# Graph attention stack: neighbour maxima over 1024 columns at once, with new step orders on all engines

### Which function is being tuned?

```python
# x (8, 1024, 256) f32, adj (8, 1024, 1024) int32
# every attention pass, here the first layer
Wh = h @ W
e_i, e_j = Wh @ a1, Wh @ a2                       # (8, 1024) each
e = leaky_relu(e_i[:, :, None] + e_j[:, None, :], 0.2)
e = where(adj == 0, MASK, e)
attention = softmax(e, axis=2)                    # needs the maximum of e_j over the neighbours of i
h_prime = elu(attention @ Wh)

# three times in the second layer
agg = attention @ x
h = layernorm(x + agg, g1[l], beta1[l])
x = layernorm(h + gelu(h @ W1[l] + b1[l]) @ W2[l] + b2[l], g2[l], beta2[l])

# the whole
x = layernorm(x + L0(x, adj)); x = layernorm(x + L1(x, adj))
x = layernorm(x + L2(x, adj)); x = layernorm(x + L3(x, adj))   # L3: softmax over axis 1
```

### What does the change do?

The maxima are taken over all 1024 columns in one instruction for each chunk: `hmax` loses its dimension of halves, the two half maxima no longer have to be joined, and the step `max` waits for both halves of the row `t_row` (in the last pass, of `s8_row`). `junk` holds 1024 columns. Where no joining with the node's own term is needed, `hmax` is used directly. All lists of `PLAN` and of `BEGIN` are replaced; the work in the other steps and in the tiles is the same. One list of each stands below; the others differ in the same way.

```diff
--- before.py
+++ after.py
...
     "slot_1": [
-        ("plain", 0, ("att0", 1), "D1.667 A1.5 G0.06"),
-        ("elu", 0, (0, 1), "D0.333"),
-        ("stats", 0, ("att0", 1), "D0.667"),
-        ("s8", 1, (0, 1), "A3.5 P1.75"),
-        ("cols", 0, (1, (4, 5)), "D3.5"),
-        ("cols", 0, (1, (6, 7)), "D5.25"),
-        ("split", 0, (1, 1), "D5.5"),
-        ("split", 0, (1, 0), "D5.75"),
-        ("rows", 0, (1, 0), "A9.25 P6.4"),
-        ("rows", 0, (1, 1), "A9.5 P6.8"),
-        ("grab", 1, ("att", 0, 0), "D7.5 A7.5"),
-        ("s8", 0, (1, 0), "A9.75 P8.5"),
+        ("split", 0, (1, 0), "D1.333"),
+        ("cols", 0, (1, (4, 5)), "D1.667"),
+        ("cols", 0, (1, (6, 7)), "D2.5"),
+        ("rows", 0, (1, 1), "A5.5 P3.5"),
+        ("split", 0, (1, 1), "D4.5"),
+        ("t", 0, (1, 1), "A9.667 P6.6"),
+        ("rows", 0, (1, 0), "A7.667 P6.8"),
+        ("grab", 1, ("att", 0, 0), "D7.5 A7.333"),
+        ("t", 0, (1, 0), "A9.333 P7.75"),
         ("elu", 1, (0, 0), "D9.5"),
-        ("plain", 1, ("att0", 0), "D12.2 A12.25 G10.06"),
-        ("t", 0, (1, 0), "A11.5 P10.667"),
-        ("stats", 1, ("att0", 0), "D11.5"),
-        ("max", 0, (1, 0, (6, 7)), "D12.4"),
-        ("t", 0, (1, 1), "A12.5 P12.5"),
-        ("max", 0, (1, 0, (0, 1)), "D12.6"),
-        ("s8", 0, (1, 1), "A12.75 P12.75"),
-        ("max", 0, (1, 0, (2, 3)), "D12.8"),
-        ("max", 0, (1, 0, (4, 5)), "D13.2"),
-        ("max", 0, (1, 1, (2, 3)), "D13.4"),
-        ("max", 0, (1, 1, (4, 5)), "D13.6"),
-        ("max", 0, (1, 1, (0, 1)), "D13.8"),
-        ("rr", 0, (1,), "A14.333 P14.167"),
-        ("max", 0, (1, 1, (6, 7)), "D14.2"),
-        ("row_term", 0, (1,), "D14.4"),
-        ("diag", 1, (), "D14.6"),
-        ("grab", 1, ("att", 0, 1), "D14.8 A14.667"),
+        ("max", 0, (1, (2, 3)), "D10.25"),
+        ("s8", 0, (1, 1), "A10.333 P10.4"),
+        ("max", 0, (1, (4, 5)), "D10.5"),
+        ("s8", 0, (1, 0), "A10.667 P10.6"),
+        ("max", 0, (1, (0, 1)), "D10.75"),
+        ("plain", 1, ("att0", 0), "D14.333 A14.667 G11.06"),
+        ("stats", 1, ("att0", 0), "D12.5"),
+        ("max", 0, (1, (6, 7)), "D13.333"),
+        ("rr", 0, (1,), "A14.333 P13.5"),
+        ("row_term", 0, (1,), "D13.667"),
+        ("diag", 1, (), "D14.667"),
     ],
 
...
 BEGIN = {
-    "slot_1": "-1.273 -1.182 -0.5 0.333 0.667 1.25 1.5 4.5 5.5 6.2 6.6 7.333 7.667 10.333 11.5 12.25",
+    "slot_1": "-1.333 -1.25 -1.083 0.5 1.333 1.667 2.5 4.5 5.5 6.2 6.4 7.25 7.5 10.2 10.8 12.5",
...
         ph, pl = sb("ph", [P, FFN_RING, HALF], F16), sb("pl", [P, FFN_RING, HALF], F16)
         adj_sb = sb("adj_sb", [P, 2, N], I32)
         t_row = sb("t_row", [P, N], F32)
-        junk = sb("junk", [P, 2, HALF], BF16)
+        junk = sb("junk", [P, 2, N], BF16)
         e1, e2 = sb("e1", [P, HC, D], F32), sb("e2", [P, HC, D], F32)
         xt = sb("xt", [P, RING, HALF], F32)
         p32 = sb("p32", [P, RING, HALF], F32)
@@ -843,7 +782,7 @@
         sp = sb("sp", [P, NC, 6], BF16)
         spr = sb("spr", [P, NC, FLAG + 1], BF16)
         rows = sb("rows", [6, N], BF16)
-        hmax = sb("hmax", [P, 2, NC], F32)
+        hmax = sb("hmax", [P, NC], F32)
         cmax, clk, cterm, resr = (sb(n, [P, NC], F32) for n in ("cmax", "clk", "cterm", "resr"))
         rinv = sb("rinv", [P, NC], F32)
         bst = sb("bst", [P, HC, 6], F32)
@@ -1594,7 +1533,7 @@
                     def split_bias(l):
                         dve.wait_ge(const_loaded, CONSTANTS)
                         catch_up()
-                        whole, part = junk[:, 0, :].bitcast(F32), junk[:, 1, 0:D]
+                        whole, part = junk[:, 0, 0:HALF].bitcast(F32), junk[:, 1, 0:D]
                         link(dve.tensor_scalar(whole, lnc[:, l, 2, :], WSCALE, None, ALU.mult))
                         for k in range(3):
                             r = slice(32 * k, 32 * k + 1)
@@ -1603,20 +1542,20 @@
                             if k < 2:
                                 link(dve.tensor_tensor(whole, whole, part, ALU.subtract))
 
-                    def maximum(g, a, half, chunks):
-
-
-                        if a == 5:
-                            dve.wait_ge(s8_made, at(s8_made, "s8", g, a, half))
-                        else:
-                            dve.wait_ge(t_made, at(t_made, "t", g, a, half))
+                    def maximum(g, a, chunks):
+
+
+                        for half in range(2):
+                            if a == 5:
+                                dve.wait_ge(s8_made, at(s8_made, "s8", g, a, half))
+                            else:
+                                dve.wait_ge(t_made, at(t_made, "t", g, a, half))
                         if a == 0:
                             dve.wait_ge(mask_made, at(mask_made, "mask", g, chunks[-1]))
                         m = u8((mask if a < 5 else maskT)[g % 2])
                         for c in chunks:
-                            col = c * N + half * HALF
-                            lag(dve.tensor_tensor_reduce(junk[:, c % 2, :], t_row[:, half * HALF:(half + 1) * HALF], m[:, col:col + HALF],
-                                                         1.0, -3e38, ALU.subtract, ALU.max, hmax[:, half, c:c + 1]))
+                            lag(dve.tensor_tensor_reduce(junk[:, c % 2, :], t_row[:, :], m[:, c * N:(c + 1) * N],
+                                                         1.0, -3e38, ALU.subtract, ALU.max, hmax[:, c:c + 1]))
 
                     def split_row_term():
                         link(dve.tensor_copy(spr[:, :, 1], cterm[:, :]))
@@ -1635,14 +1574,15 @@
                             split_row_term()
                             return
                         catch_up()
-                        link(dve.tensor_tensor(cmax[:, :], hmax[:, 0, :], hmax[:, 1, :], ALU.max))
+                        top = hmax
                         if a == 4 or a == 0:
-                            dve.tensor_scalar(flags, cmax[:, :].unsqueeze(2).broadcast_to([P, NC, 2]), -0.5, None, ALU.is_le)
+                            dve.tensor_scalar(flags, hmax[:, :].unsqueeze(2).broadcast_to([P, NC, 2]), -0.5, None, ALU.is_le)
                         else:
                             dve.memset(flags, 0.0)
-                            link(dve.scalar_tensor_tensor(out=cmax[:, :], in0=st[G][:, 1, :], scalar=TINY, in1=cmax[:, :],
+                            link(dve.scalar_tensor_tensor(out=cmax[:, :], in0=st[G][:, 1, :], scalar=TINY, in1=hmax[:, :],
                                                           op0=ALU.mult, op1=ALU.max))
-                        link(dve.scalar_tensor_tensor(out=clk[:, :], in0=cmax[:, :], scalar=1 / TINY, in1=s, op0=ALU.mult, op1=ALU.add))
+                            top = cmax
+                        link(dve.scalar_tensor_tensor(out=clk[:, :], in0=top[:, :], scalar=1 / TINY, in1=s, op0=ALU.mult, op1=ALU.add))
                         link(dve.scalar_tensor_tensor(out=cmax[:, :], in0=clk[:, :], scalar=SLOPE, in1=clk[:, :],
                                                       op0=ALU.mult, op1=ALU.max))
                         link(dve.scalar_tensor_tensor(out=cterm[:, :], in0=s, scalar=SLOPE, in1=cmax[:, :],
@@ -1654,9 +1594,8 @@
                         G = g % 2
                         t = st[G][:, 1, :]
                         catch_up()
-                        link(dve.tensor_tensor(cmax[:, :], hmax[:, 0, :], hmax[:, 1, :], ALU.max))
-                        link(dve.tensor_scalar(keep[G][:, :], cmax[:, :], -0.5, None, ALU.is_gt))
-                        link(dve.scalar_tensor_tensor(out=cmax[:, :], in0=cmax[:, :], scalar=1 / TINY, in1=keep[G][:, :],
+                        link(dve.tensor_scalar(keep[G][:, :], hmax[:, :], -0.5, None, ALU.is_gt))
+                        link(dve.scalar_tensor_tensor(out=cmax[:, :], in0=hmax[:, :], scalar=1 / TINY, in1=keep[G][:, :],
                                                       op0=ALU.mult, op1=ALU.mult))
                         link(dve.tensor_tensor(cmax[:, :], t, cmax[:, :], ALU.add))
                         link(dve.scalar_tensor_tensor(out=clk[:, :], in0=cmax[:, :], scalar=SLOPE, in1=cmax[:, :],
```

More of the change, by code:

```diff
@@ L71 @@
[L71 to L82, removed]
@@ new lines @@
+        ("mask", 0, (2,), "D-1.857"),
+        ("proj", 0, (0, 2), "A-1.808 P-1.833"),
+        ("mask", 0, (3,), "D-1.81"),
+        ("proj", 0, (0, 3), "A-1.769 P-1.8"),
+        ("proj", 0, (0, 4), "A-1.731 P-1.767"),
+        ("split", 0, (0, 0), "D-1.762"),
+        ("proj", 0, (0, 5), "A-1.692 P-1.733"),
+        ("mask", 0, (4,), "D-1.714"),
+        ("proj", 0, (0, 6), "A-1.654 P-1.7"),
+        ("proj", 0, (0, 7), "A-1.615 P-1.667"),
+        ("split", 0, (0, 1), "D-1.667"),
+        ("rows", 0, (0, 0), "A-1.577 P-1.633"),
@@ new lines @@
+        ("mask", 0, (5,), "D-1.619"),
+        ("s8", 0, (0, 0), "A-1.538 P-1.6"),
+        ("mask", 0, (6,), "D-1.571"),
+        ("t", 0, (0, 0), "A-1.5 P-1.567"),
+        ("rows", 0, (0, 1), "A-1.462 P-1.533"),
```

(253 more changed lines are left out.)

712 lines of the change are left out of this document (198 added, 514 removed), and 26 rows, old and new, of the table BEGIN.

### Where does the old version spend its time?

The page is one execution under the profiler, slowest core; times in us unless marked ns, Lnnn a source line. Parts: engine busy times, 40 slices in busy tenths (PEclk is TensorE's granted clock), DMA queues, the critical chain, the costliest instruction groups (busy, mean ns, idle before and its releaser), DMA issues. The chain is left out here.

```text
span 3457.5 us, 50881 instructions
## 1 busy us (share of the span) xinstructions
PE 3224.4 (93%) x17780; PEld 2302.2 (67%) x17780; DVE 2714.8 (79%) x8079; ACT 1735.3 (50%) x3111; POOL 189.0 (5%) x166
## 2 busy tenths in 40 slices
PE   6899898999999999999998999999998899999997
PEld 4566676667666677766775667766676677776665
DVE  4788788887668888887757888888776888888776
ACT  3544444445554444445564444444556444444554
POOL 0000000000000000000000000000000000000000
PEclk8999999999999999999999999999999999999999
DMA  6100101020100000102010000002100000000000
GB/s 179 49 1 1 50 1 49 1 85 26 37 13 1 1 25 1 37 26 85 13 37 1 1 25 1 37 1 72 40 25 25 1 1 25 1 25 1 1 1 25
DMA packets 43901, 88.88 MB, mean 26 GB/s; under 512 B 5984, under 2 KB 27904, under 8 KB 43648
## 3 DMA queue, kind: packets, MB, share of 16 engines
q1 hardware_dynamic: 43648, 85.65, 7.4%
HBM read 70.96 MB, written 14.68 MB: 25 GB/s over the span
## 5 line engine op out<-in xcount | busy, mean ns | idle before, releaser
L1295 PE MATMUL acc<-feat,p 128*128 128x258 f32 x4096 | 969.7, 388 | 31.0 <-ACT p L1477 29.7
L1295 PEld LDWEIGHTS acc<-feat,p 128*128 128x128 f32 x4096 | 776.6, 192 | 190.7 <-ACT p L1477 49.8
L1477 ACT ACTIVATE p<-xt,st 128x512 f32<-128x512 f32 x640 | 445.9, 720 | 564.7 <-DVE xt L1812 558.2
L1812 DVE SCALAR_TENSOR_TENSOR xt<-s_row,n8t,vu 128x512 f32<-128x512 f32 x768 | 551.3, 745 | 225.8 <-PE vu L1274 191.5
L1334 PE MATMUL vu<-yT,w1h 128*128 128x512 f16 x1536 | 462.0, 383 | 35.4 <-ACT ph L1493 19.8
L1490 ACT ACTIVATE p<-vu,b1c 128x512 f32<-128x512 f32 x384 | 264.0, 687 | 402.2 <-PE vu L1334 396.1
L1618 DVE CUSTOM_DVE_ANT_0 junk<-t_row,mask 128x512 bf16<-128x512 f32 x640 | 404.6, 686 | 1.0
L1505 POOL TENSOR_TENSOR rstd<-vare,neg_half 128x4 f32<-128x4 f32 x160 | 188.3, 1177 | 3261.4 <-DVE vare L1676 3261.4
L1349 PE MATMUL acc<-w2h,ph 128*128 128x256 f16 x1536 | 364.2, 273 | 0.0
L1349 PE MATMUL acc<-w2l,ph 128*128 128x256 f16 x1536 | 364.0, 273 | 0.0
L1272 PE MATMUL vu<-maskT,ident_big 128*128 128x512 fp8e4 x768 | 296.3, 386 | 38.0 <-DVE xt L1812 34.4
(11 more groups left out here) (156 smaller groups left out, 3984.9 us busy)
## 6 DMA issues: line engine op xcount, KB each, us to landing
adj_sb<-in_adj_dram SPq DMA_DIRECT2D x64, 512.0 KB, 4.2
x_in<-in_x_dram SPq DMA_DIRECT2D x8, 1024.0 KB, 5.6
out_dram<-x_cur SPq DMA_DIRECT2D x16, 512.0 KB, 3.0
adj_sb<-in_L_gnn_W_dram SPq DMA_DIRECT2D x6, 1024.0 KB, 6.8
w1h<-w_split SPq DMA_DIRECT2D x9, 512.0 KB, 3.2
w1l<-w_split SPq DMA_DIRECT2D x9, 512.0 KB, 4.3
w2h<-w_split SPq DMA_DIRECT2D x9, 512.0 KB, 6.0
w2l<-w_split SPq DMA_DIRECT2D x9, 512.0 KB, 7.1
```

The costliest lines, as they stand in the source:

```text
L1295: last = pe.matmul(acc[:, c, 0:R], p32[:, s, c * P:(c + 1) * P], moving(g, a)[:, j, :], start=(j == 0), stop=(j == NC - 1 and a not in (0, ...
L1477: act.activation(p32[:, s, :], xt[:, A % RING, :], ACT.Exp, bias=t_j).then_inc(p_made, 1)
L1812: dve.scalar_tensor_tensor(out=xt[:, A % RING, :], in0=s8_row[g][:, half * HALF:(half + 1) * HALF], scalar=n8t[g][:, j:j + 1], in1=vu[:, T ...
```

### How long did it take before?

| | |
|---|---|
| median of 3 runs | 3459.56 us (3459.05 to 3459.82) |
| profiled execution | 3459.41 us, span 3457.5 us |
| mean granted clock of TensorE | 0.974 |
| TensorE matmul busy | 3224.4 us (93%) |
| VectorE busy | 2714.8 us (79%) |
| ScalarE busy | 1735.3 us (50%) |
| GpSimd busy | 189.0 us (5%) |

### What was predicted before the run?

The prediction took TensorE as the limit, with 233 us idle and about 90 us of low clock to win from. About 30 us less idle and 12 us of clock gave 3460 - 42 = 3418 us, range 3370 to 3462 us.

### Faster or slower?

New time over old: 0.9876, so faster.

The kernel after takes 3415.9 us (median of 4 runs, 3413.91 to 3419.19) where the kernel before takes 3459.31 us (3456.13 to 3459.82). The ratio is 0.9876, with a 95% interval of 0.9861 to 0.9890: 43 us, or 1.2%, faster. The profiled execution took 3415.68 us.

What follows compares the result with a forecast made beforehand.

Steps and rivals of the forecast that it cites:

- What bounds the kernel: TensorE: 3224 us of the 3457 us span are matmul; to win are 233 us idle and about 90 us of low clock.
- The vector work saved: VectorE reductions: two halves cost 1538 ns, the whole 1299 ns; 239 ns less, 384 times, 92 us.
- none of it was directly on TensorE's path: Saved VectorE work acts only through TensorE's waits: 36.3 us exponentials, 34.4 us score tiles, 22.0 us scaled columns.
- Less idle time by 30 us: TensorE's waits: less vector work and an order that shortens waits take about 30 us off 233 us idle.
- an assumed eighth: The share of TensorE's 233 us idle time expected to go, about 30 us.
- its small steps: TensorE's other 140 us of idle time, spread over small steps and the set-up, whose own 11.6 us wait stays.
- 12 us from the clock, as the longer gaps go: TensorE's low clock: some 12 us of the 90 us of missing full-speed work come back with fewer longer gaps.
- The way to the other side: Whole reductions start later, in 1.3 us blocks before score tiles; 15 us added waits and low clock, 3475 us; slower at 0.12.
- the sum: Whole kernel: 30 us less idle and 12 us less low clock, 3460 - 42 = 3418 us.

### Why was the prediction right on the time, and where its steps missed?

The prediction was 3418 us and the time 3415.9 us. The main cause of the gain is the new orders of the steps: with them and the old reduction in halves the kernel took 3434.7 us, 26 of the 43 us. The longer reduction gave the other 19 us (the two come from separate sets of runs and add to 45), and only on top of those orders: with the old orders it made the kernel 92 us slower, each whole reduction standing at the later of the two places of its halves, and 123 us slower with the steps spread evenly over the old places. New orders with the two halves apart, as the old ones have them, were not tried, so 26 us is what these lists give and not the most that orders alone can.

Where TensorE gained is read from the distances between the starts of its matmuls. With the new orders and the old reduction, the stalls ahead of the hidden tiles (the first matmuls of the feed-forward passes) fell from 42 to 3 us and those ahead of the matmuls of the attention's aggregation from 105 to 80 us, while those ahead of the score tiles (the starts of the attention tiles) rose from 56 to 100 us. The orders do not keep VectorE out of TensorE's way everywhere; they trade some waits for others, and more go than come.

That place and not amount decides was shown inside the new order as well: with the four reduction steps that stand beside the last pass of each pair's first graph placed one to two tiles earlier and nothing else changed, the kernel took 3455.9 us, 40 us more, at the same busy time of VectorE.

- **What bounds the kernel** was said to be TensorE, with the gain in its idle time and in the low clock. The traces agree: the matmuls' own work is 3040 us in both kernels, worked out from the distances between their starts. The Trainium skill, "Perfetto Trace Analysis", section "Identifying the Most-Contended Engine", warns that matmul busy time is no good measure of how close a kernel is to its limit, because the instructions are pipelined. This case's trace agrees that it misleads: TensorE is "93% busy" before, while stalls and low clock make up 388 of 3428 us (11%), as a record of 0.38 us hides up to 0.16 us of waiting behind a matmul whose successor could start after 0.22 us. The 233 us of idle time that the prediction started from are therefore less than what there was to win.
- **The vector work saved** was put at 92 us, as 239 ns for each of 384 chunks. This step missed by more than a factor of two. Busy time fell by 38 us. The durations of the records were added as if each instruction ran alone; from start to start two halves take 1.23 us and the whole 1.15 us, so 0.08 us a chunk, some 30 us, and 8 us more came from the joins of two half maxima that fell away (48 of about 0.17 us). With the new orders and the reduction in halves VectorE was busy 2711.9 us, 35 us more than with the whole one.
- **That none of it was directly on TensorE's path** was right in kind, but the value was larger than a small share: 35 us less vector work gave 19 us in the new order.
- **Less idle time by 30 us**: in the prediction's own measure, the gaps between records, it was about 32 us (233 us before, 210 us after, of which some 9 us are missing records). By the starts the stalls fell by 40 us, from 327 to 287 us; the rest of them had been hidden in the busy time. The size was right by luck: it was an assumed eighth, not worked out, and which waits would shrink was partly wrong. The waits that went are those for the scaled columns (22.0 to 6.1 us), a third of those for the exponentials (36.3 to 24.8 us) and those of the hidden tiles of the feed-forward passes (35 us to none), which the prediction had among its small steps. The wait for the score tiles, which it counted among those that would shrink, rose from 34.4 to 57.2 us.
- **12 us from the clock, as the longer gaps go**: this step missed. There were 29 gaps of TensorE above 2 us after and 30 before, and the mean granted clock stayed at 0.974. The work lost at 1.2 GHz fell by 5 us only, from 61 to 56 us; where one pair of graphs gives way to the next, the trace shows a stretch of 17 us at 1.2 GHz beside a cluster of waits of up to 3.6 us. The Trainium skill, "TensorE: Matmul & The Clock Gate", section "What's actually happening", says that the throttled state is the default and that activity releases it; the trace agrees in so far as the low stretches lie where the gaps cluster.
- **The way to the other side**, that the whole reduction needs both halves of the row, starts later and blocks the score tiles, was given 3475 us. The time did not go that way, though the mechanism is real where the orders do not allow for it: in the old orders the whole reduction cost 92 us. What the prediction did not see is that the new lists allow for it. In three lists with a feed-forward pass (slot_4 to slot_6) they place the last part of the row at 8.7 to 9.5 of 32, where the old ones had it at 15.5 to 17.5; beside the last pass of a pair's first graph (slot_10) they complete it no earlier, but put the reductions behind the last tile. The new orders do lose at the turn between pairs, as the prediction feared: stalls and low clock of the first passes of the two graphs (slot_0 and slot_1) went from 21 to 28 us each time, or by 2 us if what stands behind a slot's last tile is counted in that slot. But with the new orders and the reduction in halves the same stretch counts 30 us, so it is the orders and not the length of the reduction that cost it.

So the two errors of the sum, 12 us expected of the clock where 5 came and 30 us of waiting where 40 us of stalls went, nearly cancel. The close agreement of the total was luck and says little for the terms.

What stays open: which of the many moved steps carry the 26 us of the orders. The one stretch whose gain holds wherever it is cut is the last feed-forward pass of a pair's second graph and the attention pass ahead of it (slot_7, 12.3 to 5.4 us of stalls and low clock each time), and putting one of its transpositions back to directly ahead of its reader cost at most 5 us of the whole time. Moving the reductions that stand beside the last pass of each pair's first graph to behind its last tile in the old order made the kernel 12 us slower, as the wait moved there (5.80 us each of four times), so that move alone does not pay. Within the new order the same place is 40 us better than one to two tiles earlier; which of the other moves makes the difference was not tried.

### What carries over to other kernels?

A longer instruction on an engine off the bottleneck is bought with a later start and a longer block. Before fusing two, look at when its last input is ready and at what the bottleneck engine has queued while it runs; here the same fusion gave 19 us in one order and cost 92 us in another. Size the saving by distances from start to start in a timeline, not by adding durations of records. And read a pipelined engine's reserve from its start distances as well: its gaps show only the stalls that outlast the tail of the last record. When stalls are counted by stretches, say where a stretch is cut: here one cut gave the last pass of a pair's first graph 6.4 us of gain each time and another gave it none.

### What did the runs show of the hardware?

- VectorE's reductions overlap when they follow each other: records of 686 ns start every 0.61 us, records of 1220 ns every 1.15 us, and the 83 ns accumulator read overlaps the start of the next reduction.
- Four steps on VectorE, moved by one to two tiles in one list that runs four times, are worth 40 us of 3416 us: with them TensorE has a single wait of 9.02 us each time, and the mean granted clock of the profiled execution is 0.969 instead of 0.974.
